# Value matmuls of attention issued as four quarters of the queries between the score matmuls

### Which function is being tuned?

```python
x = x + attention(layernorm(x))          # x is (4, 1024, 128)
x = x + moe(layernorm(x))

def attention(x):
    q, k, v = (heads(x @ w.T) for w in (w_q, w_k, w_v))      # (4, 16, 1024, 8)
    scores = einsum('bhqd,bhkd->bhqk', q, k) / sqrt(8)
    out = einsum('bhqk,bhkd->bhqd', softmax(scores), v)
    return merge_heads(out) @ w_o.T
```

### What does the change do?

Each step's value matmuls are split by queries in four parts of 128 columns. One part follows each pair T, S, where all of the values had stood behind the fourth pair. All waits of the values stand ahead of the first part; the completion is signalled by the last. The accumulation starts and stops once for the bank, in the first part of a half's first step and the last part of its last. On ScalarE, the evictions that had followed a step's third exponential (transposed attention, normalized rows, logits, counts, the gate's exponent) follow its fourth.

```diff
-OWN_ORDER = (("T", 0), ("S", 0), ("T", 1), ("S", 1), ("T", 2), ("S", 2), ("T", 3), ("S", 3))
+OWN_ORDER = (("T", 0), ("S", 0), ("V", 0), ("T", 1), ("S", 1), ("V", 1),
+             ("T", 2), ("S", 2), ("V", 2), ("T", 3), ("S", 3), ("V", 3))
+V_PARTS = 4
...
-                        if p == 2:
+                        if p == 3:
                             if n - 1 in TURN_AT:
...
-            def values(n):
+            def values(n, part):
...
-                if s == 0:
-                    pe.wait_ge(vaug_ready, (g + 1) * HG)
-                if t == 0 and n > 0:
-                    pe.wait_ge(acc_copied, n // TB)
-                pe.wait_ge(exp_done, (n + 1) * HG)
+                queries = slice(part * CH // V_PARTS, (part + 1) * CH // V_PARTS)
+                if part == 0:
+                    if s == 0:
+                        pe.wait_ge(vaug_ready, (g + 1) * HG)
+                    if t == 0 and n > 0:
+                        pe.wait_ge(acc_copied, n // TB)
+                    pe.wait_ge(exp_done, (n + 1) * HG)
                 for j in range(HG):
-                    mm = pe.matmul(ps[32 * j:32 * j + 32, ACC, :], v_aug[:, g % 2, t, j, :],
-                                   probs[:, n % 2, j, :], start=(t == 0), stop=(t == TB - 1),
+                    mm = pe.matmul(ps[32 * j:32 * j + 32, ACC, queries], v_aug[:, g % 2, t, j, :],
+                                   probs[:, n % 2, j, queries], start=(t == 0 and part == 0),
+                                   stop=(t == TB - 1 and part == V_PARTS - 1),
                                    tile_position=(0, 32 * j))
-                mm.then_inc(pv_done, 1)
+                if part == V_PARTS - 1:
+                    mm.then_inc(pv_done, 1)
...
+                        elif kind == "V":
+                            values(n, j)
...
-                    values(n)
```

### What does the profiler show before the change?

How to read it: one execution, slowest core, us unless ns; L and a number is a source line. 1 busy time by engine, 2 the same in 40 slices (tenths; PEclk the granted TensorE clock), 3 DMA queues, 4 the chain that set the end, 5 groups by cost and what they waited for, 6 DMA issues and landing times.

```text
span 972.3 us, 16218 instructions
## 1 busy us (share of the span) xinstructions
PE 874.3 (90%) x5818; PEld 344.0 (35%) x5818; DVE 748.4 (77%) x989; ACT 666.1 (69%) x1346; POOL 171.7 (18%) x352
## 2 busy tenths in 40 slices
PE   4497999999988999998899999888798889999997
PEld 2132222222222222222222222222222259778977
DVE  5697999999988899998889999887883034444445
ACT  3385888888866888887778888777578854333332
POOL 5164000000022000001200000120334112300623
PEclk9698999999999999999999999999889999999999
DMA  5743820220202021120201011000000000221224
GB/s 144 125 115 95 211 51 1 51 47 4 52 1 50 1 51 31 22 45 1 34 2 34 1 34 32 4 2 1 4 25 29 12 7 6 75 59 47 66 75 119
DMA packets 53117, 42.88 MB, mean 44 GB/s; under 512 B 7888, under 2 KB 45872, under 8 KB 53040
## 3 DMA queue, kind: packets, MB, share of 16 engines
q1 hardware_dynamic: 50992, 37.66, 16.4%
q0 software_dynamic: 2048, 4.20, 1.5%
HBM read 24.92 MB, written 16.52 MB: 43 GB/s over the span
## 4 chain that ended last, share of the span: by engine, by line
PE 73%; DVE 14%; ACT 6%; issue 3%; DMA 2%; POOL 1%; SPq 0%; POOLq 0%; DVEq 0%
PE ps L947 23%; PE ps L895 21%; DVE neg_max L1213 9%; ACT probs L720 6%; PE ps L1080 6%; PE ps L881 6%; PE ps L1103 5%; PE ps L1070 4%; PE ps L830 2%; PE ps L1090 2%; PE ps L912 2%; DVE attn L1256 1%; PE ps L963 1%; DVE rden L1253 1%; PE ps L981 1%
## 5 line engine op out<-in xcount | busy, mean ns | idle before, releaser
L1213 DVE TENSOR_REDUCE neg_max<-ps 128x1 f32<-128x1024 f32 x512 | 600.8, 1219 | 60.5 <-PE ps L881 54.7
L720 ACT ACTIVATE probs<-ps 128x512 f32<-128x512 f32 x1024 | 532.0, 604 | 113.3 <-PE ps L895 113.0
L881 PE MATMUL ps<-k_aug,q_aug 48*128 48x512 bf16 x1024 | 337.3, 389 | 35.1 <-DVE neg_max L1213 19.7
L895 PE MATMUL ps<-q_aug,k_aug 51*128 51x512 bf16 x1024 | 317.3, 386 | 41.2 <-ACT probs L720 31.3
L947 PE MATMUL ps<-probs,v_aug 128*32 128x512 f32 x2048 | 275.6, 611 | 0.1
L895 PEld LDWEIGHTS ps<-q_aug,k_aug 51*128 51x128 bf16 x1024 | 76.7, 94 | 326.8 <-ACT probs L720 246.3
L881 PEld LDWEIGHTS ps<-k_aug,q_aug 48*128 48x128 bf16 x1024 | 72.5, 94 | 115.5 <-DVE neg_max L1213 98.8
L559 POOL CAST max_split<-neg_max 128x32 bf16<-128x32 f32 x15 | 3.1, 209 | 362.3 <-DVE neg_max L1213 362.3
L1392 DVE TENSOR_TENSOR probs<-probs,ps 128x352 f32<-128x352 f32 x46 | 24.0, 521 | 55.9 <-ACT probs L788 50.7
L788 ACT ACTIVATE probs<-ps 128x352 f32<-128x352 f32 (+1 forms) x78 | 37.0, 474 | 41.2 <-PE ps L1070 28.6
L1103 PE MATMUL ps<-xn,probs 128*128 (+1 forms) x468 | 64.7, 275 | 0.0
(11 more groups left out here) (128 smaller groups left out, 542.2 us busy)
## 6 DMA issues: line engine op xcount, KB each, us to landing
q_parts<-probs SPq DMA_DIRECT2D x24, 128.0 KB, 2.3
k_parts<-probs SPq DMA_DIRECT2D x24, 128.0 KB, 2.3
q_aug<-q_parts SPq DMA_DIRECT2D x32, 96.0 KB
k_aug<-k_parts SPq DMA_DIRECT2D x32, 96.0 KB
probs<-x_sorted SPq DMA_DIRECT2D x46, 64.0 KB
y_sorted<-probs SPq DMA_DIRECT2D x46, 64.0 KB, 1.5
w<-L_ffn_w_eDF SPq DMA_DIRECT2D x2, 1408.0 KB, 8.4
x_sorted<-zeros SPq DMA_DIRECT2D x7, 384.0 KB, 2.8
```

The source lines that it names most:

```text
L720: act.activation(probs[:, n % 2, HEAD_ORDER[p], :], ps[:, ring_bank("scores", n, p), :], ACT.Exp).then_inc(exp_done, 1)
L881: mm = pe.matmul(ps[:, tr_bank(w) + half, :], q_aug[rows, g % NG, pair, t * P:(t + 1) * P], k_aug[rows, g % NG, pair, half * CH:(half + 1) ...
L895: pe.matmul(ps[:, ring_bank("scores", n, place), :], k_aug[rows, g % NG, pair, t * P:(t + 1) * P], q_aug[rows, g % NG, pair, half * CH:(ha ...
L1213: dve.tensor_reduce(neg_max[:, w // UNITS % 2, u:u + 1], ps[:, tr_bank(w):tr_bank(w) + 2, :], mybir.AxisListType.XY, ALU.max, negate=True) ...
```

### What were the times without the change?

| what | value |
|---|---|
| profiled execution | 974.14 us, span 972.3 us |
| TensorE matmul busy | 874.3 us, 90% |
| VectorE busy | 748.4 us, 77% |
| ScalarE busy | 666.1 us, 69% |
| mean granted clock of TensorE | 0.979 |
| idle of VectorE before the row maxima (L1213) | 60.5 us |
| idle of ScalarE before the exponentials (L720) | 113.3 us |

### Did it help?

Run time went up by 27.5%.

The changed kernel takes 1243.4 us (median of 4 runs, 1238.5 to 1246.3) against 974.7 us before (median of 4): a ratio of 1.275, 95% interval 1.271 to 1.279. It is slower by 269 us, 153 us above the upper end of the predicted range. The profiled execution took 1244.6 us, with a span of 1242.8 us and a mean granted clock of 0.783, where the kernel before had 0.979.

A forecast was written before the change was run, and what follows sets the result against it. VectorE was taken as the bound, TensorE close behind; 0.26 to 0.4 us more in each of 256 steps put 67 to 100 us on the path, less some 10: 1045 us, between 995 and 1090 in 8 cases of 10.

The forecast's parts named there:

- The price of a changeover: Between pairs and values on TensorE: 0.09 us in, 0.13 out; three more blocks cost 0.66 us a step.
- TensorE's step: Pairs 0.9, changeover in 0.09, values 1.00 and three more blocks 0.66: 2.65 us, over VectorE's 2.39.
- the first quarter's wait for the fourth exponential: Second loop, now holding back T1 to T3: 2.4 to 2.8 us a step, unable to hide the first cost.
- half of each changeover hidden: Milder case for the attention steps: about 30 us come on the path, where full cost gives 67 to 100.
- four times the weight loads: Added on TensorE by the split values, named beside three more changes each way between pairs and values.
- The kernel is bound by VectorE: Where the change acts, two row maxima of 1.2 us make up a step, which begins every 2.39 us.
- the other side: Changeovers hide wholly, S no longer held behind values, VectorE's idle halves by 30 us: 945 us; chance of faster 0.11.

### Why was the prediction right in its direction and wrong in its size?

The forecast was slower, 1045 us between 995 and 1090; measured were 1243.4 against 974.7 us.

**The main cause is TensorE's clock, which the prediction left out.** It priced every step at full clock, so a lower clock stood in its sum as nothing. The changed kernel ran 501 us of its attention (345 from 96 us on, 156 before the end) at half the clock, where a step took 4.5 us and not 2.8. When four dense float32 matmuls were put in behind each fall, 11 us of added work in all, the granted clock rose from 0.50 to 1.00 inside the burst and stayed, the kernel took 1073.65 us, and 170 us of the 269 were gone; without the bursts' own 11 us that is 181. The Trainium skill, "TensorE: Matmul & The Clock Gate", Part 1, says that the throttled clock is the default state and activity releases it. The traces agree in part: 0.50 after waits, back at 1.00 in the dense burst; but in the 345 us at 0.50 TensorE's records cover 343, and the clock stayed low.

What the alternation of pairs and quarters did was not to make the clock fall: it also ran for 460 us at 1.00. The falls came after waits for VectorE (0.53 to 0.68 us each near 90 us, 4.16 us at 897), and the kernel before had them at the same places in the program. It was out of them in under 10 us, as was the kernel with all four quarters behind the fourth pair near 100 us; with two blocks of two quarters the clock came back within some 10. With four changeovers each way a step it stayed down until 441 us. So the four changeovers kept it low; what about them does (the pauses, or how little of the array works at a time) was not separated. It rose at 441 us, 3 us behind a set of four transposes at 437.9; since a like set at 416.6 and eight float32 matmuls at 426.7 had not lifted it, what ended that stretch stays open.

What sign the page before gave, in its row of granted clocks (40 slices of 24.3 us):

```profile
PEclk9698999999999999999999999999889999999999
```

Beside the 0.6 ahead of the attention's steps it dips to 0.8 in the slice from 73 us and in the two from 681; the view by windows resolves these dips to 0.50 at 82 to 84 us, at 92 to 98 and at 704 to 708, in a kernel whose TensorE was dense right behind them. A change that thins out TensorE there had to be asked whether it would still come back.

**The price of a changeover was right.** The prediction took 0.09 us into the values and 0.13 out of them. Measured at full clock: pair to quarter 0.32 where pair to pair is 0.23, so 0.09 in; a block of two quarters 0.57 and of one 0.36, so 0.21 for a quarter and 0.15 out. TensorE's step was put at 2.65 us and came to 2.79, of which 0.07 is the first quarter's wait for the fourth exponential. 256 steps at 2.79 and not 2.39 are 102 us, and with the clock kept up the kernel was 97 us slower than before, or 86 without the bursts; 1073.65 us lies inside the predicted range; two terms that its sum didn't have, the evictions' -14 us and the bursts' +11, nearly cancel there. The lower end of that range is not borne out by the prediction's own terms: with half of each changeover hidden its sum gives 2.65 less 0.33, 2.32 us a step, which is under 2.39 and costs nothing, where it said 30 us. The Trainium skill, "TensorEngine Tiling (Array Packing)", Tiling Modes, says that a change of tiling mode drains TensorE. The traces agree so far as a cost appears only where pairs of half-height tiles and strips of 32 columns meet; that it is a drain rather than an exposed weight load was not separated.

**It is the changeovers and not the number of matmuls.** The prediction named four times the weight loads among what is added, and charged nothing for them beside the changeovers; that was right. With all four quarters behind the fourth pair, and so the same 8192 small matmuls, the block of values took 1.01 us against 1.00 undivided, and the kernel 966.7 us.

**"The kernel is bound by VectorE" was wrong by 0.13 us a step.** The prediction read two maxima of 1.2 us as a step of 2.39. Records of successive maxima overlap: with two blocks of two quarters, seven of them took 7.99 us, one every 1.13, while TensorE's half step was 1.11; so VectorE needs 2.26. In the kernel before they start 1.25 and 1.14 us apart in turn (399.62, 400.87, 402.01), so every other one was late, and with records of 1.22 us almost no idle time shows it. What held the step at 2.39 was a loop through TensorE and ScalarE. In the timeline of the kernel before, the first T of a step and the weight load of the fourth:

```profile
400.20 0.39 PE L895 MATMUL ps<-q_aug,k_aug 51*128 51x512 bf16 x1
...
401.27 0.09 PEld L895 LDWEIGHTS ps<-q_aug,k_aug 51*128 51x128 bf16 x1 [0.29 <-ACT probs L720]
```

The exponential of the first T starts at 400.62, the fourth T waits for it, since it takes one of only three banks, the values follow at 401.59, and the next step begins behind their 1.00 us at 402.59: 0.42 + 0.65 + 0.32 + 1.00 = 2.39. With quarters 1 and 2 behind the second pair and 3 and 4 behind the fourth, the kernel took 929.07 us (ratio 0.951), 38 us less than with all four behind the fourth pair (966.7), and TensorE's step was 2.22 us; 256 steps shorter by 0.13 are 33 us. The gain that the prediction named for the other side, less held behind 1.00 us of values, is thus real; whether it comes by the exponentials or by the scores for the maxima was not separated, and at four changeovers a step it is buried.

**The moved evictions were taken for nothing.** Alone they made the kernel faster, 963.3 against 977.1 us, ratio 0.988 (0.984 to 0.991), and VectorE's idle before the maxima fell by 14.5 us: at the place where the traces were read, ScalarE waits less for a transpose ahead of an exponential that frees a bank (0.59 us where it was 1.09).

From before to after, then, in medians against the 977.1 us of the kernel before beside these runs: moved evictions -14 us; splitting in place about +3, within the spread; spreading over four places +96 at full clock (1073.65 less 966.7 and 11 for the bursts); low clock +181. That sums to +266 us, which is 1243.4 less 977.1. Each is the difference of two kernels in this order; that the evictions gain as much with four blocks a step was not shown.

### What carries over to other kernels?

Count the changeovers between ways of dividing the array: here one costs 0.09 us in and 0.15 out at full clock, four a step cost more than the step had to spare, and two left the gain of the interleaving standing. Look at the granted clock's row for dips in the kernel before and ask what TensorE does right behind each; here four changeovers a step kept half the clock for 345 us, and a short dense burst shows what share of the loss that is. Before an engine is called the bound, compare the pitch of its instructions in a long run without waits (1.13 us here) with the length of one record (1.22).

### What did the runs show of the hardware that was not expected?

- The same instruction pattern ran for 345 us at a granted clock of 0.50 and for 460 us at 1.00: the level depended on what came before it. Four float32 matmuls of 128x512 on the whole array, 5.02 us from the first to what followed (5.87 at the second place), made the difference.
- At 0.50 pair and quarter took 1.13 us against 0.68 at full clock, 1.66 times and not twice: a quarter started 0.54 behind its pair and the next pair 0.59 behind the quarter. Pairs in a row at 0.50 stand 0.40 to 0.43 apart, and a second quarter in a block adds 0.42 to 0.43, so the changeovers took some 0.11 to 0.14 in and 0.16 out, against 0.09 and 0.15.
- Dividing value matmuls of 512 columns into four of 128, back to back on four strips of 32 columns, cost 0.01 us of 1.00.
